# The opening of a gated cross-attention kernel: setup and first attention in one unrolled stage

### What does this kernel compute?

```python
    def _L0_xattn_ref(hidden_states, memory_tokens, memory_mask):
...
        scale = 1.0 / jnp.sqrt(jnp.asarray(D, hidden_states.dtype))
        scores = jnp.einsum('bsd,bmd->bsm', hidden_states, memory_tokens) * scale
...
        scores = jnp.where(memory_mask[:, None, :], scores, neg_inf)
        attn = jax.nn.softmax(scores, axis=-1)
        readout = jnp.einsum('bsm,bmd->bsd', attn, memory_tokens)
...
    x = x + jnp.tanh(g_xattn[0]) * _L0_xattn_ref(_layernorm(x, axis=-1), ctx_2048, mask_BxS2_bk0)
    x = x + jnp.tanh(g_ffn[0]) * _L0_ffn_ref(_layernorm(x, axis=-1), L0_ffn_gate_w, L0_ffn_expert_gate_up, L0_ffn_expert_down, L0_ffn_shared_gate_up, L0_ffn_shared_down, L0_ffn_shared_gate_vec)
    x = x + jnp.tanh(g_xattn[1]) * _L1_xattn_ref(_layernorm(x, axis=-1), L1_xattn_W_qkv, L1_xattn_W_o, L1_xattn_beta_q, L1_xattn_beta_k, L1_xattn_gate, L1_xattn_log_tau, ctx_2048, ctx_2048, 54)
    x = x + jnp.tanh(g_ffn[1]) * _L1_ffn_ref(_layernorm(x, axis=-1), L1_ffn_W_up, L1_ffn_W_gate, L1_ffn_W_down)
```

### Which lines change?

One function, `attend_picked`, takes the place of `setup` and `attention(0, picked=True)`, and all its 32 steps are written out without a loop. The bias rows of the chosen chunks are gathered by indirect loads from a copy in DRAM; x comes in four parts, and the statistics of a batch's rows are taken four batches ahead; the choice of chunks reaches the load queue over a transpose in PSUM. The context has six buffers, the scores two PSUM banks that the maximum and the exponential read directly, the turned operands four banks. The scores stay products of halves; the product with the context is one native fp32 product per chunk, so the halves of the probabilities and of the context are gone.

```diff
...
+            NCR = 6
+            W = SLOTS * P
...
+                CR = [sb(f"CR{n}", [P, SLOTS, D]) for n in range(NCR)]
+                XHAT = [sb(f"XHAT{n}", [P, D]) for n in range(2)]
+                QH, QL = ([sb(f"{n}{u}", [P, KD, S], F32R) for u in range(2)] for n in ("QH", "QL"))
+                TH, TL = ([sb(f"{n}{u}", [P, KD, W], F32R) for u in range(2)] for n in ("TH", "TL"))
+                PR, PT = [sb(f"PR{n}", [P, W]) for n in range(2)], [sb(f"PT{n}", [P, SLOTS, S]) for n in range(2)]
+                neg, total, inv, factor = sb("neg", [P, B]), sb("total", [P, B]), sb("inv", [P, B]), sb("factor", [P, B])
+                SP, OB, ring = [bank(f"S{n}") for n in range(2)], [bank(f"O{n}") for n in range(2)], [bank(f"ring{n}") for n in range(4)]
...
+                    for t in range(-2, B):
+                        if 0 <= t:
+                            place_of["p", t, 0] = len(place_of)
+                        if t + 2 < B:
+                            place_of["x", t + 2, 0] = len(place_of)
+                            for k in range(KD):
+                                place_of["k", t + 2, k] = len(place_of)
...
+                def wait_emptied(eng, kind, b, n=0):
+                    if kind == "p":
+                        eng.wait_ge(ring_free, b + 1)
+                    else:
+                        eng.wait_ge(low_done, 3 * b + (0 if kind == "x" else 1 + n) + 1)
+                X_PARTS = [(0, 4), (4, 8), (8, 16), (16, B)]
...
+                    load_rows(1)
+                    sp.wait_ge(bias_ready, 1)
+                    sp.dma_start(chunk_bias_dram.rearrange("(b c) p -> b c p", b=B), chunk_bias[:]).then_inc(bias_out, 16)
+                    sp.wait_ge(placed, 1)
+                    def load_context_parts(b):
+                        rows = [sp.value_load(places[0:1, n * B + b:n * B + b + 1], min_val=0, max_val=B * M - P) for n in range(SLOTS)]
+                        for n, row in enumerate(rows):
+                            sp.dma_start(CR[b % NCR][:, n, :], context_rows[bass.ds(row, P), :]).then_inc(ctx_in[b % NCR], 16)
+                    for b in range(B):
+                        if b >= NCR:
+                            sp.wait_ge(pv_done, b - NCR + 1)
+                        load_context_parts(b)
+                        if b in (1, 3):
+                            load_rows(b // 2 + 2)
...
+                    pool.wait_ge(bias_out, 16)
+                    pool.wait_ge(bias_ready, 1)
+                    for n in range(SLOTS):
+                        pool.indirect_dma_start(picked_bias[0:B, n * P:(n + 1) * P], None, chunk_bias_dram,
+                                                bass.IndirectOffsetOnAxis(bias_row[0:B, n:n + 1], 0)).then_inc(biased, 16)
+                    pool.wait_ge(eps_done, 1)
+                    pool.tensor_tensor(RSTD[0:S, 0:4], VEPS[0:S, 0:4], MHALF[0:S, 0:4], ALU.pow).then_inc(rstd_done, 1)
+                    for b in range(4, B):
+                        pool.wait_ge(eps_done, b - 2)
+                        pool.tensor_tensor(RSTD[0:S, b:b + 1], VEPS[0:S, b:b + 1], MHALF[0:S, b:b + 1], ALU.pow).then_inc(rstd_done, 1)
...
+                    def turn_context(b):
+                        pe.wait_ge(ctx_in[b % NCR], 16 * SLOTS * (b // NCR + 1))
+                        for k in range(KD):
+                            out_ = take_ring("k", b, k)
+                            for c in range(SLOTS):
+                                last = pe.transpose(out_[:, c * P:(c + 1) * P], CR[b % NCR][:, c, k * P:(k + 1) * P], ident[:])
+                            last.then_inc(ring_full, 1)
+                    def scores(b):
+                        wait_emptied(pe, "k", b, KD - 1)
+                        if b == 0:
+                            pe.wait_ge(biased, 16 * SLOTS)
+                            pe.wait_ge(consts, 9)
+                        if b >= 2:
+                            pe.wait_ge(probs, b - 1)
+                        for k in range(KD):
+                            for q, m in ((QH, TH), (QH, TL), (QL, TH)):
+                                pe.matmul(SP[b % 2][0:S, 0:W], q[b % 2][:, k, :], m[b % 2][:, k, :], start=k == 0 and q is QH and m is TH, stop=False)
+                        pe.matmul(SP[b % 2][0:S, 0:W], pick_row[:, cols(b, S)], picked_bias[:], start=False, stop=True).then_inc(scores_full, 1)
...
+                    def weigh(b):
+                        wait_emptied(pe, "p", b)
+                        if b >= 2:
+                            pe.wait_ge(updated, b - 1)
+                        for c in range(SLOTS):
+                            last = pe.matmul(OB[b % 2][0:S, 0:D], PT[b % 2][:, c, :], CR[b % NCR][:, c, :], start=c == 0, stop=c == SLOTS - 1)
+                        last.then_inc(pv_done, 1)
...
+                    for t in range(-2, B):
+                        if 0 <= t + 1 < B:
+                            scores(t + 1)
+                        if t >= 0:
+                            turn_probs(t)
+                        if t + 2 < B:
+                            turn_rows(t + 2)
+                            turn_context(t + 2)
+                        if t == 0:
+                            pe.wait_ge(scalars, 2)
+                        if t >= 0:
+                            weigh(t)
...
+                    for t in range(-2, B):
+                        if t >= 0:
+                            if t >= 2:
+                                act.wait_ge(pv_done, t - 1)
+                            empty("p", t, 0, PT[t % 2][:], SLOTS * S)
+                        if 0 <= t + 1 < B:
+                            act.wait_ge(neg_max, t + 2)
+                            if t + 1 >= 2:
+                                act.wait_ge(ring_full, filled("p", t - 1))
+                            act.activation(PR[(t + 1) % 2][0:S, :], SP[(t + 1) % 2][0:S, 0:W], ACT.Exp, bias=neg[0:S, t + 1:t + 2],
+                                           accum_out=total[0:S, t + 1:t + 2]).then_inc(probs, 1)
+                        if t + 2 < B:
+                            if t >= 0:
+                                act.wait_ge(scores_full, t + 1)
+                            empty("x", t + 2, 0, QH[t % 2][:], KD * S, scale=float(D) ** -0.5)
+                            for k in range(KD):
+                                empty("k", t + 2, k, TH[t % 2][:, k:k + 1, :], W)
...
+                    def greatest(b):
+                        dve.wait_ge(scores_full, b + 1)
+                        dve.tensor_reduce(neg[0:S, b:b + 1], SP[b % 2][0:S, 0:W], AX.X, ALU.max, negate=True).then_inc(neg_max, 1)
+                    def low(b):
+                        if b >= 2:
+                            dve.wait_ge(scores_full, b - 1)
+                        dve.wait_ge(high_done, 3 * b + 1)
+                        dve.scalar_tensor_tensor(out=QL[b % 2][:], in0=ring_of("x", b)[:, 0:KD * S].rearrange("p (c s) -> p c s", c=KD), scalar=float(D) ** -0.5,
+                                                 in1=QH[b % 2][:].bitcast(F32), op0=ALU.mult, op1=ALU.subtract).then_inc(low_done, 1)
+                        for k in range(KD):
+                            dve.wait_ge(high_done, 3 * b + 2 + k)
+                            dve.tensor_tensor(TL[b % 2][:, k, :], ring_of("k", b, k)[:, 0:W], TH[b % 2][:, k, :].bitcast(F32), ALU.subtract).then_inc(low_done, 1)
+                    def update(b):
+                        dve.wait_ge(pv_done, b + 1)
+                        dve.scalar_tensor_tensor(out=XN[0:S, b, :], in0=OB[b % 2][0:S, 0:D], scalar=factor[0:S, b:b + 1], in1=XN[0:S, b, :],
+                                                 op0=ALU.mult, op1=ALU.add).then_inc(updated, 1)
...
-                    for c in range(MC):
-                        for n_ in range(SLOTS):
-                            o = picked_bias[0:B, n_ * P:(n_ + 1) * P]
-                            last = dve.scalar_tensor_tensor(out=o, in0=chunk_bias[:, c, :], scalar=here[:, n_, c:c + 1], in1=o,
-                                                            op0=ALU.mult, op1=ALU.add)
-                        chain(last)
...
+                    dve.tensor_scalar(chunk_bias[:, 0:MC - 1, :], mask_u8[:, 0:(MC - 1) * P].rearrange("b (c p) -> b c p", p=P), 1.0, -NEG,
+                                      ALU.subtract, ALU.mult).then_inc(bias_ready, 1)
+                    dve.wait_ge(place_t, 1)
+                    dve.tensor_copy(places[:], OB[0][0:1, 0:SLOTS * B]).then_inc(placed, 1)
+                    for b in range(4):
+                        last = measure_in(b)
+                    dve.wait_ge(chain, last)
+                    for b in range(4):
+                        last = linked(dve.bn_aggr(MV[0:S, b, :], stats[0:S, b, :]))
+                    dve.wait_ge(chain, last)
+                    dve.tensor_scalar(VEPS[0:S, 0:4], MV[0:S, 0:4, 1], LN_EPS, None, ALU.add).then_inc(eps_done, 1)
...
+                    low(0)
```

(160 more changed lines are left out.)

121 lines of the change are left out of this document (57 added, 64 removed).

### Where does the old version spend its time?

One profiled execution on the slowest core, in us unless ns is written; L12 is line 12 of the kernel. 1 busy time (PEld: TensorE's weight loads), 2 busy tenths in 40 slices (PEclk: granted clock), 3 DMA queues, 4 the chain that ended last, 5 costly groups with the idle time before them and its releaser, 6 DMA issues. The chain is left out here.

```text
span 1652.2 us, 28519 instructions
## 1 busy us (share of the span) xinstructions
PE 1382.6 (84%) x8302; PEld 1142.3 (69%) x8302; DVE 1037.9 (63%) x3323; ACT 737.5 (45%) x1527; POOL 467.0 (28%) x426
## 2 busy tenths in 40 slices
PE   0576776488889699999994799999999999539997
PEld 0455655488888577777773587877778787429997
DVE  9577776454544434423323788988888887483665
ACT  0355554244444244444443455555555555115443
POOL 1333232265464400000005544354444511200000
PEclk9999999699999899999996899999999999759999
DMA  2222221433333335333335233333333320100011
GB/s 83 64 76 76 63 76 51 136 93 101 87 93 103 116 103 179 109 111 109 111 98 171 64 105 133 101 135 116 115 129 102 133 83 32 62 16 1 21 30 30
DMA packets 100944, 149.60 MB, mean 91 GB/s; under 512 B 17274, under 2 KB 88492, under 8 KB 96716
## 3 DMA queue, kind: packets, MB, share of 16 engines
q1 hardware_dynamic: 84428, 120.87, 23.1%
q0 software_dynamic: 16384, 27.11, 5.9%
HBM read 111.05 MB, written 36.83 MB: 89 GB/s over the span
## 5 line engine op out<-in xcount | busy, mean ns | idle before, releaser
L1095 POOL DMA_INDIRECT a1c_GY<-rows_y,POS x128 | 146.3, 1143 | 332.9 <-POOLq L2064 296.1
L1182 PE MATMUL a1c_O<-a1c_PT,a1c_CR 128*128 128x100 f32 x1536 | 198.6, 274 | 0.0
L1182 PEld LDWEIGHTS a1c_O<-a1c_PT,a1c_CR 128*128 128x128 f32 x1536 | 187.9, 194 | 0.9 <-ACT a1c_PT L1225 0.8
L1140 PE MATMUL a1c_S<-a1c_T,a1c_Q 128*100 128x482 f32 (+1 forms) x384 | 163.9, 577 | 1.8 <-ACT a1c_Q L1225 1.0
L2134 PE MATMUL e_GU<-WG,e_XT 128*128 x460 | 156.6, 463 | 0.5 <-issue 0.3
L2218 DVE TENSOR_TENSOR e_HS<-e_HS,e_GU 128x176 f32<-128x176 f32 x115 | 38.9, 338 | 184.4 <-ACT e_HS L2178 184.4
L1225 ACT ACTIVATE a1c_T<-a1c_ring 128x512 f32<-128x512 f32 x192 | 113.7, 599 | 90.7 <-PE a1c_ring L1164 90.0
L1107 POOL TENSOR_SCALAR a1c_sure<-a1c_left,a1c_fin,gains 100x1 f32<-100x1 f32 x32 | 61.1, 1911 | 266.7 <-DVE a1c_fin L1375 266.7
L1651 POOL DMA_INDIRECT rows_x<-m_XROW,POS x96 | 97.8, 1019 | 96.6 <-DVE m_XROW L1957 69.1
L457 POOL TENSOR_TENSOR a0p_NL<-a0p_CR,a0p_NH 128x1024 fp32r<-128x1024 f32 x32 | 75.2, 2350 | 156.1 <-ACT a0p_NH L661 156.1
L1164 PE MATMUL a1c_ring<-ident,a1c_CR 128*128 128x128 f32 x768 | 117.2, 280 | 2.4 <-ACT a1c_XT L1225 1.6
(11 more groups left out here) (367 smaller groups left out, 3564.4 us busy)
## 6 DMA issues: line engine op xcount, KB each, us to landing
a1c_CR<-in_ctx_dram SPq DMA_DIRECT2D x32, 1408.0 KB
a0p_CR<-in_ctx_dram SPq DMA_DIRECT2D x128, 128.0 KB, 2.1
e_XR<-rows_x SPq DMA_DIRECT2D x115, 136.0 KB, 2.1
rows_y<-e_YO SPq DMA_DIRECT2D x115, 128.0 KB, 1.7
a1c_CR<-_ffn_expert_gate_up_dram SPq DMA_DIRECT2D x16, 352.0 KB
XN<-in_x_dram SPq DMA_DIRECT2D x4, 800.0 KB
out_dram<-XN SPq DMA_DIRECT2D x8, 400.0 KB
a1c_CR<-n_L_ffn_expert_down_dram SPq DMA_DIRECT2D x16, 176.0 KB, 4.5
```

The lines of the kernel that those rows point to most:

```text
L1095: pool.indirect_dma_start(GY[b % FLY][0:S, k, :], None, rows_y, bass.IndirectOffsetOnAxis(POS[0:S, b * TOP_EXPERTS + k:b * TOP_EXPERTS + k ...
L1140: last = pe.matmul(SP[n][0:S, 0:w], Q[:, k, :], T[:, k, c0:c0 + w], start=k == 0, stop=k == KD - 1)
L1182: last = pe.matmul(OB[:, k * S:(k + 1) * S], CR[b % NCR][:, c, k * P:(k + 1) * P], PT[:, c, :], start=c == 0, stop=c == MC - 1)
```

### How fast was the old version?

| | us |
|---|---|
| median of 3 runs (lowest, highest) | 1657.23 (1656.94, 1659.16) |
| the profiled execution: its own time | 1654.0 |
| the profiled execution: span | 1652.2 |
| first product of scores, start | 53.93 |
| two successive steps, start of their scores | 256.38, 262.66 |
| the same at another place | 199.69 (end of one), 206.50 (end of the next) |
| PE / DVE / ACT / POOL busy in 200 to 250 us | 36.43 / 38.34 / 27.39 / 16.43 |
| granted clock of TensorE in 200 to 250 us | 0.93 |

### What was expected?

The prediction took the first attention stage, fully on the path, as bound by a 6.5 us loop per batch. Head 30 plus steps 25 gave 55 us, less a few for unseen waits: 1603 us, range 1587 to 1618.

### Did it help?

Run time went down by 4.4%.

The changed kernel takes 1584.9 us (1581.83 to 1587.14, 4 runs) where the kernel before takes 1657.67 us (1656.94 to 1659.16, 4 runs): the ratio is 0.9559, 95% interval 0.9541 to 0.9577, and 72.8 us are gone. The profiled execution has a span of 1580.1 us.

The account below looks back on a forecast made before the run.

Parts of the forecast that it names:

- The head: Stretch before the first score product: without 48 mask operations and measuring 4 batches instead of 32, scores start at 24, saving 30 us.
- the new stage: First attention, all 32 batches: 1.9 + 31 x 6.5 + 6 = 209 us instead of 234, saving 25 more.
- the bias rows: Term of the chain that stays before the first scores: put at 3.3 us.
- The old stage: First attention before the change: 234 us for 32 batches, about 7.0 each without the last batch's 8 us tail.
- The native product: Weighted product on TensorE: four native products replace twelve rounded ones, 1.8 us for 1.4; TensorE holds about 5.4 us a batch.
- The new step: One batch of the new first attention: 6.5 us, set by a loop of added durations and waits between.
- VectorE's loop: Path from scores over maximum, small work, QL, two low parts and seven score products, with waits: 6.5 us, setting the step.
- VectorE's small work and update: Term of the 6.5 us loop, after the maximum: put at 1.9 us.
- ScalarE's loop: The step's other path, with exponential 0.91, QH 0.35 and two copies of 0.59: 6.1 us.
- GpSimd's subtraction: GpSimd's 2.35 us split around the weighted product in the old steps, counted only as work that goes.
- The way to the other side: Unrolled code or loads' queue starves TensorE: step 8.2 us, 53 us given back, later first load, kernel 1665 us; slower 0.02.

### Why was the prediction right in direction and too small?

The main cause of the 72.8 us is twofold. The head is shorter by 30.5 us, since setup no longer stands as a stage of its own: with the old setup put back ahead of the new steps the kernel took 1606.48 us, 24 us more, although its steps together took 7 us less. And the 31 steps are shorter by 41.1 us, most of it because context loads no longer come late: the kernel before, unrolled, with four context buffers instead of two and nothing else, took 1625.8 us against 1653.94 us without the buffers, a step of 6.17 us against 7.00. (Differences are taken between ratios to the kernel before, which ran beside each.) The native fp32 product, which the change is named after, is the smallest of the three: with the halves put back in the new stage the kernel took 1598.29 us, 0.0090 of the time before or 15 us more than with the native product.

- The head, foretold to bring the first score product to 24 us instead of 53.93: it came at 23.33. Right, though two errors inside it about cancel, which is luck: the bias rows took 0.87 us and not 3.3, while a four-column operation beside it took 3.00. The 3.33 us from which the bias rows were sized began at 2.54 in the kernel before, beside a GpSimd memset from 2.35 to 5.10.
- The old stage, taken as 234 us from first score product to last weighted product with steps of 7.0 us: 233.1 (53.93 to 287.03), and a step of 7.16. The size was right, its cause was not named. The prediction built the new step from instructions alone and never said that the old one held waits for loads: TensorE waited 22.7 us for the context between 60 and 200 us. With two context buffers a load could be issued only when GpSimd had ended its subtraction two batches earlier, and it came too late for the next transposes. Adding two buffers to the unrolled kernel before, and nothing else, cut the step from 7.00 to 6.17 us.
- The native product, foretold at 1.8 us for 1.4: the eight instructions take 1.89 us. TensorE was busy 44.99 of 50 us between 100 and 150 us, 5.25 us a step where 5.4 was foretold. It still waits 0.59 us ahead of the scores in each step, so the longer product does not show as time of its own.
- The new step, put at 6.5 us by VectorE's loop, with 6.1 by ScalarE's: this is the step of the sum that failed. It is 5.84, and both loops have that length. The terms were durations added end to end, 6.21 us, and about 0.3 for waits, but instructions that follow one another on one engine start before the one ahead has ended. VectorE's small work and update, put at 1.9 us, last 1.89 when their seven durations are added (0.40, 0.42, 0.14, 0.18, 0.13, 0.15, 0.47), and take 1.52 from start to start: this is 0.38 of the 0.66 us. The maximum, put at 0.68, takes 0.61 to the next start, and the waits are nearer 0.1 than 0.3. On ScalarE the exponential, put at 0.91, takes 0.66 to the next start.
- So the new stage, put at 209 us from first score product to last weighted product, took 190.1 (23.33 to 213.43). Its scores started 5.87 us apart on average, and 31 x (6.5 - 5.87) is 19.5 us, the whole gap between the 54 us that were forecast and the 73 that came.
- That VectorE's loop sets the step: refuted. With three small VectorE operations (0.7 us, the statistics of the incoming rows) moved behind the low parts the kernel took 1583.24 us, the same. ScalarE's loop is as long, and it runs not over the maximum, as the prediction had it, but over the copy of the turned probabilities: the exponential starts 0.40 us after that copy starts and 0.27 after the maximum has ended.
- A term that was left out: the mask product on 32 rows. TensorE waits 0.39 us ahead of its weight load and 0.23 ahead of the next. With the old setup, whose mask product has 128 rows, these waits are gone and the middle steps take 5.56 us where they take 5.84 here; 0.23 of that lies at this place. No run changed the mask product alone.
- GpSimd's subtraction was named only as work that goes. Left out of the old steps (with four buffers) it brought 1625.8 down to 1619.19 us: it held VectorE's normalising, 0.99 us instead of 0.43. In the new order it does not hold normalising: with the halves put back there, normalising takes 0.40 us, and the 0.45 us that the step is longer go with the low part of the probabilities on VectorE, 0.55 us.
- The range of 1587 to 1618 us ended 2 us above the measured time. It was laid around a step of 6.5 us: its fast end allows 70 us of gain, and 73 came.
- The way to the other side, unrolled code or the load queue starving TensorE, did not come: TensorE waits for no context load in the new steps. The queue itself waited 29.7 us for the weighted product between 30 and 210 us, so it has room, if little.

How the parts add up: the head 30.5, the steps 41.1, the tail 3.1, the later stages minus 2.6, together 72.1, which is the difference of the two profiled spans. Within the 41.1, by mask products: unrolling 5 (nothing of it seen in the total time, 1653.94 us), buffers 26 (30 by total time), native product 14, and minus 3 for the new order. The old order with four buffers and halves took 6.17 us a step and the new order with six buffers and halves 6.28, so the new order shows no gain of its own; the wait at its mask product of 32 rows stands against it. The granted clock between 60 and 200 us rose with all this from 0.94 to 1.00. With buffers alone it rose from 0.96 to 1.00, and by TensorE's busy time per step (5.04 and 4.85 us) at most 0.19 of the 0.83 us gained there can be the clock's, an estimate.

### What carries over to other kernels?

Before pricing a new step, say of the old one which wait it holds; a step longer than any engine's work hides a late load or a loop, and here two more buffers were worth 26 us where the native product was worth 14. Build a loop from start-to-start distances on the trace, not from durations, which count the overlap of neighbours again, and follow it over what an instruction stands behind on its own engine as well as over the operand that it waits for. Where two engines' paths through a loop meet at the same moment, take work out of both or leave it.

### What did the hardware show that was not expected?

In the head of the changed kernel a VectorE operation of 32x4 elements took 3.00 us, while neighbours took 0.15 to 0.27:

```profile
5.12 3.08 POOL L253 TENSOR_SCALAR_AFFINE_SELECT p_pick_row<-p_pick_row 32x3200 bf16<-32x3200 bf16 x1
5.22 3.00 DVE L420 TENSOR_SCALAR p_start<-p_ids 32x4 f32<-32x4 f32 x1
```

GpSimd's select ended at 8.20 and VectorE's operation at 8.22. In the kernel before, an operation on 100x1 elements with both inputs in SBUF took 2.29 us at 85.11, beside GpSimd's subtraction from 85.02 to 87.38:

```profile
85.02 2.36 POOL L457 TENSOR_TENSOR a0p_NL<-a0p_CR,a0p_NH 128x1024 fp32r<-128x1024 f32 x1 [5.31 <-ACT a0p_NH L661]
...
85.11 2.29 DVE L970 TENSOR_TENSOR a0p_small<-a0p_small,short_gain 100x1 f32<-100x1 f32 x1
```

With a subtraction of 1.89 us added on GpSimd the new kernel took 1610.52 us when it ran beside VectorE's normalising and 1587.45 us when it ran beside VectorE's low parts, which read PSUM. The Trainium skill's page SBUF — State Buffer, section Who interferes with whom, says that the one of the two engines that issues first keeps the shared pair of ports for its whole instruction and the other blocks; the traces agree, as VectorE's held instructions end 0.02 to 0.15 us after GpSimd's.

Neighbours on VectorE overlap: it is 0.61 us from the start of a 0.69 us maximum to the next start. The Trainium skill's page VectorE: DVE Perf Modes, section The DRAIN you can't avoid, says that the next operation starts when the pipeline is empty, and earlier if it is not held; the trace agrees with the second for this pair.
